# Another layout for the bf16 copy of W1, an earlier start of its cast, and the heads' query scores by single banks

### What does this kernel compute?

```python
q, k, v = x @ Wq + bq, x @ Wk + bk, x @ Wv + bv        # per head
pattern = softmax(where(causal, q k^T / 8, -100000.0))
x = layernorm(x + (pattern v) Wo + bo)
probs = softmax(x @ w_router); sel = argmax(probs); wgt = probs[sel]
for e in range(8):
    out += (sel == e) * wgt * (relu(x @ w1[e] + b1[e]) @ w2[e] + b2[e])
x = layernorm(x + out)
```

### Which lines change?

The bf16 copy of W1 becomes 32 pieces of 128 partitions x 16 KB, each in the order in which its SBUF slot holds it. A piece is loaded by one DMA, where four were issued. The cast is made by pieces, four DMAs each with rows of 256 elements (1024 before); eight pieces are cast from when Wv is in, the others where all were. Loads of W1 wait for the cast of their piece. In the scores by queries each head's bank has its own pair of semaphores, its own matmuls (the causal mask behind them) and its own reduction.

```diff
+EARLY_CASTS = 8
+IN_BANK = [[q, sum(1 for p in PIECES[:q] if p[0] == "S")] for q in range(NQ + 1)]
-    w1b_h = nc.dram_tensor("w1b", [EX, Dm, FF], BF16, kind="Internal")
+    w1b_h = nc.dram_tensor("w1b", [2 * NB, 128, 8 * KB], BF16, kind="Internal")
-    w1_p = w1b_h.ap().rearrange("e (dc p) f -> dc p e f", p=128)
+    w1_p = w1_h.ap().rearrange("e (dc p) f -> dc p e f", p=128)
+    w1b_p = w1b_h.ap().rearrange("n p (e i f) -> n i p e f", e=8, i=4)
 def piece(n):
-            return [(W1g[n % RING][:, :, i, :], w1_p[4 * k + i][:, :, b * 256:(b + 1) * 256])
-                    for i in range(4)]
+            return ar[:, G + n % RING * 16 * KB:G + (n % RING + 1) * 16 * KB].bitcast(BF16), w1b_h[2 * b + k]
+    def cast(n):
+        return s_wc[n % 3], 64 * (n // 3 + 1)
 # GpSimd
+            def cast_w1(n):
+                if n >= 3:
+                    g.wait_ge(*cast(n - 3))
+                b, k = divmod(n, 2)
+                for i in range(4):
+                    g.dma_start(w1b_p[n, i], w1_p[4 * k + i][:, :, b * 256:(b + 1) * 256]
+                                ).then_inc(s_wc[n % 3], 16)
+            g.wait_ge(s_wvin, 80)
+            for n in range(EARLY_CASTS):
+                cast_w1(n)
             g.wait_ge(s_qk, 64)
...
-            for n in range(32):
-                q, e = divmod(n, 8)
-                if n >= 3:
-                    g.wait_ge(s_wc[n % 3], 16 * (n // 3))
-                g.dma_start(w1b_h[e, :, q * 1024:(q + 1) * 1024],
-                            w1_h[e, :, q * 1024:(q + 1) * 1024]).then_inc(s_wc[n % 3], 16)
+            for n in range(EARLY_CASTS, 2 * NB):
+                cast_w1(n)
 # SyncE
             for b in range(1, NB):
-                if b % 4 == 0:
-                    for i in range(3):
-                        s.wait_ge(s_wc[i], 16 * len(range(i, 2 * b + 8, 3)))
+                s.wait_ge(*cast(2 * b))
...
+                s.wait_ge(*cast(2 * b + 1))
                 s.wait_ge(s_u, NPASS * b)
                 weights(4 * b + 1)
 # TensorE, score_piece
                 for hh in range(2):
                     p0 = 64 * hh
+                    t.wait_ge(s_s1free[hh], IN_BANK[q][hh])
                     mm = t.matmul(ps[:, hh, 0:w], ...)
...
-                mm.then_inc(s_s1, 1)
+                    mm.then_inc(s_s1[hh], 1)
 # VectorE, piece_max
-                v.reduce_max(stq[:, tq % 2, :, pc], ps[:, 0:2, 0:w], AX.X).then_inc(s_s1free, 1)
+                for hh in range(2):
+                    v.wait_ge(s_s1[hh], IN_BANK[q][hh] + 1)
...
+                        v.reduce_max(stq[:, tq % 2, hh, pc:pc + 1], ps[:, hh, 0:w], AX.X
+                                     ).then_inc(s_s1free[hh], 1)
```

More of the change, by code:

```diff
@@ L215, in piece @@
         if k < 2:
-            return [(W1g[n % RING][:, :, i, :], w1_p[4 * k + i][:, :, b * 256:(b + 1) * 256])
-                    for i in range(4)]
-        return [(W2g[n % RING], w2_p[:, :, 2 * b + k - 2, :])]
+            return ar[:, G + n % RING * 16 * KB:G + (n % RING + 1) * 16 * KB].bitcast(BF16), w1b_h[2 * b + k]
+        return W2g[n % RING], w2_p[:, :, 2 * b + k - 2, :]
     def loaded(n):
@@ L223, in loaded @@
         if n % 4 < 2:
-            return s_w1[n % RING], 64 * sum(m % 4 < 2 for m in before)
+            return s_w1[n % RING], 16 * sum(m % 4 < 2 for m in before)
         return s_w2[n % RING], 16 * sum(m % 4 >= 2 for m in before)
+    def cast(n):
+        return s_wc[n % 3], 64 * (n // 3 + 1)
     def sem(name):
@@ L241, in build_nc @@
     s_qk, s_qkev, s_v, s_vev = sem("qk_mm"), sem("qk_ev"), sem("v_mm"), sem("v_ev")
-    s_s1, s_s1free, s_red, s_mfin = sem("s1_mm"), sem("s1_read"), sem("s1_red"), sem("max_fin")
+    s_s1, s_s1free = [sem("s1_mm0"), sem("s1_mm1")], [sem("s1_read0"), sem("s1_read1")]
+    s_mfin = sem("max_fin")
     s_s2, s_exp, s_av = sem("s2_mm"), sem("exp"), sem("av_mm")
@@ L362, in _ @@
             g.wait_ge(s_bst, 16)
-            for n in range(32):
-                q, e = divmod(n, 8)
-                if n >= 3:
-                    g.wait_ge(s_wc[n % 3], 16 * (n // 3))
-                g.dma_start(w1b_h[e, :, q * 1024:(q + 1) * 1024],
-                            w1_h[e, :, q * 1024:(q + 1) * 1024]).then_inc(s_wc[n % 3], 16)
+            for n in range(EARLY_CASTS, 2 * NB):
+                cast_w1(n)
             def weights(n):
-                for dst, src in piece(n):
-                    g.dma_start(dst, src).then_inc(s_w2[n % RING], 16)
+                dst, src = piece(n)
+                g.dma_start(dst, src).then_inc(s_w2[n % RING], 16)
             g.wait_ge(s_omm, 16)
@@ L426, in _, with weights @@
                 s.dma_start(xst[:, k % 2, :], x_t[k]).then_inc(s_xin[k % 2], 16)
+            def weights(n):
+                dst, src = piece(n)
+                s.dma_start(dst, src).then_inc(s_w1[n % RING], 16)
             s.wait_ge(s_qk, 64)
@@ L434, in _ @@
             s.dma_start(b1c[0:40, 0, :], bhl_h[:, 0:256]).then_inc(s_b1[0], 16)
-            for i in range(3):
-                s.wait_ge(s_wc[i], 16 * len(range(i, 8, 3)))
             for n in range(2):
-                for dst, src in piece(n):
-                    s.dma_start(dst, src).then_inc(s_w1[n], 16)
+                s.wait_ge(*cast(n))
+                weights(n)
             for k in range(16):
@@ L447, in _ @@
                     s.dma_start(xr[:, (k + 2) % 4, :], x_t[k + 2]).then_inc(s_rx[(k + 2) % 4], 16)
-            def weights(n):
-                for dst, src in piece(n):
-                    s.dma_start(dst, src).then_inc(s_w1[n % RING], 16)
             s.wait_ge(s_omm, 16)
@@ L483, in score_piece @@
                 g, c = GROUPS[gi]
-                t.wait_ge(s_s1free, q)
                 if kind == "M":
+                    for hh in range(2):
+                        t.wait_ge(s_s1free[hh], IN_BANK[q][hh])
                     if gi >= 8:
@@ L490, in score_piece @@
                                          Mb[:, gi % 2, i, :], identb[:, :])
-                    mm.then_inc(s_s1, 1)
+                    mm.then_inc(s_s1[0], 1)
                     return
@@ L501, in score_piece @@
                                   tile_position=(p0, 0))
[L502 to L509, removed]
+                    for m in range(2 if pc == g else 0):
+                        mm = t.matmul(ps[:, hh, w - 128 + 64 * m:w - 64 + 64 * m],
+                                      maskQ[p0:p0 + 64, m, :], eye64[p0:p0 + 64, :],
+                                      start=False, stop=(m == 1), tile_position=(p0, 0))
+                    mm.then_inc(s_s1[hh], 1)
             def scores(x):
@@ L515, in scores @@
                 if d == 0:
-                    t.wait_ge(s_s1free, M_AT[gi] + 1)
+                    t.wait_ge(s_s1free[0], M_AT[gi] + 1)
                 for i in range(2):
@@ L623, in _ @@
                     values(x)
-            t.wait_ge(s_s1free, NQ)
+            for hh in range(2):
+                t.wait_ge(s_s1free[hh], IN_BANK[NQ][hh])
             t.wait_ge(s_wo, 16)
@@ L810, in piece_max @@
                 g, c = GROUPS[gi]
-                v.wait_ge(s_s1, q + 1)
                 if kind == "M":
+                    v.wait_ge(s_s1[0], q + 1)
                     if gi >= NMR:
                         v.wait_ge(s_s2, 2 * (LAST[gi - NMR] + 1))
-                    v.tensor_copy(mrow[:, gi % NMR, :], psb[0][:, 0:512]).then_inc(s_s1free, 1)
+                    v.tensor_copy(mrow[:, gi % NMR, :], psb[0][:, 0:512]).then_inc(s_s1free[0], 1)
                     return
@@ L818, in piece_max @@
                 if gi >= 2 and tq == 0 and pc == 0:
[L819 to L823, removed]
-                v.reduce_max(stq[:, tq % 2, :, pc], ps[:, 0:2, 0:w], AX.X).then_inc(s_s1free, 1)
-                if pc == g:
-                    v.wait_ge(s_s1free, q + 1)
+                    v.wait_ge(s_s1[0], M_AT[gi - 2] + 1)
+                for hh in range(2):
+                    v.wait_ge(s_s1[hh], IN_BANK[q][hh] + 1)
+                    if g == 0:
+                        v.reduce_max(Mb[:, gi % 2, tq, 64 * hh:64 * hh + 1], ps[:, hh, 0:w], AX.X,
+                                     negate=True).then_inc(s_s1free[hh], 1)
+                    else:
+                        v.reduce_max(stq[:, tq % 2, hh, pc:pc + 1], ps[:, hh, 0:w], AX.X
+                                     ).then_inc(s_s1free[hh], 1)
+                if g > 0 and pc == g:
+                    for hh in range(2):
+                        v.wait_ge(s_s1free[hh], IN_BANK[q][hh] + 1)
                     v.reduce_max(Mb[:, gi % 2, tq, 0:128:64], stq[:, tq % 2, :, 0:g + 1], AX.X,
```

### What does the profiler show before the change?

One profiled execution on the slowest core, in us unless ns is written; L12 is line 12 of the kernel. 1 busy time (PEld: TensorE's weight loads), 2 busy tenths in 40 slices (PEclk: granted clock), 3 DMA queues, 4 the chain that ended last, 5 costly groups with the idle time before them and its releaser, 6 DMA issues.

```text
span 2419.9 us, 36674 instructions; the slowest of 8 cores (2362.4 to 2419.9 us)
## 1 busy us (share of the span) xinstructions
PE 1648.6 (68%) x11537; PEld 832.9 (34%) x11537; DVE 1028.3 (42%) x1159; ACT 682.4 (28%) x1320; POOL 143.2 (6%) x172
## 2 busy tenths in 40 slices
PE   0999666676777773634877966776677856775684
PEld 0444333333323331223334423443344423442341
DVE  1113666666666631331432443234332433243247
ACT  2332344544454441211122201221122102210224
POOL 3000300000000000004000000000000000000002
PEclk9999889989999996867889988898888978898896
DMA  9100499988899999487365457545765467446633
GB/s 161 61 27 1 83 103 113 102 107 117 111 113 111 108 141 163 145 164 220 70 119 97 100 105 140 99 87 98 137 120 91 93 116 122 84 92 122 106 70 139
DMA packets 224620, 263.86 MB, mean 109 GB/s; under 512 B 6466, under 2 KB 144338, under 8 KB 224394
## 3 DMA queue, kind: packets, MB, share of 16 engines
q0 software_dynamic: 81232, 164.60, 45.3%
q1 hardware_dynamic: 143218, 96.90, 19.3%
HBM read 382.99 MB, written 88.49 MB: 195 GB/s over the span
## 4 chain that ended last, share of the span: by engine, by line
PE 34%; SPq 28%; DVE 15%; DMA 14%; issue 6%; another core or an unknown queue 1%; ACT 1%; POOL 1%; DVEq 0%; ACTq 0%; POOLq 0%
SPq L451 22%; PE ps L691 12%; DVE arena L824 10%; DMA arena<-w1b 6%; SPq L464 6%; DMA arena<-x 5%; PE ps L591 5%; PE ps L499 4%; PE ps L603 2%; DMA arena<-wv 2%; PE ps L733 2%; PE ps L557 1%; PE ps L742 1%; PE ps L563 1%
## 5 line engine op out<-in xcount | busy, mean ns | idle before, releaser
L1034 DVE SCALAR_TENSOR_TENSOR arena<-ps,arena 128x1024 f32<-128x1024 f32 (+1 forms) x368 | 471.9, 1284 | 757.0 <-PE ps L769 512.8
L691 PE MATMUL ps<-arena 128*128 x3072 | 542.2, 320 | 120.5 <-DMA arena<-w1b 57.5
L1165 ACT ACTIVATE arena<-ps 128x256 bf16<-128x256 f32 x368 | 141.4, 384 | 1025.7 <-PE ps L733 996.9
L691 PEld LDWEIGHTS ps<-arena 128*128 128x128 bf16 x3072 | 299.6, 100 | 316.6 <-issue 213.4
L824 DVE TENSOR_REDUCE arena<-ps 128x2 f32<-128x1024 f32 (+3 forms) x288 | 314.6, 1092 | 153.8 <-PE ps L499 103.3
L1086 ACT ACTIVATE arena<-ps 128x1024 bf16<-128x1024 f32 (+1 forms) x320 | 269.0, 892 | 327.5 <-PE ps L538 168.7
L769 PE MATMUL ps<-arena 128*128 128x512 bf16 x448 | 138.4, 450 | 222.2 <-DMA arena<-w 196.4
L499 PE MATMUL ps<-arena 64*128 64x512 bf16 (+3 forms) x640 | 121.7, 368 | 151.2 <-DVE arena L824 137.8
L769 PEld LDWEIGHTS ps<-arena 128*128 128x128 bf16 x448 | 42.0, 108 | 313.6 <-issue 295.4
L1170 ACT COPY arena<-ps 128x256 bf16<-128x256 bf16 x368 | 135.0, 367 | 19.5 <-PE ps L742 10.0
L499 PEld LDWEIGHTS ps<-arena 64*128 64x128 bf16 x640 | 38.7, 94 | 263.2 <-issue 262.8
(11 more groups left out here) (161 smaller groups left out, 1257.8 us busy)
## 6 DMA issues: line engine op xcount, KB each, us to landing
w1b<-w POOLq DMA_DIRECT2D x32, 2048.0 KB, 58.4
arena<-w1b SPq DMA_DIRECT2D x128, 512.0 KB, 17.8
arena<-w POOLq DMA_DIRECT2D x32, 2048.0 KB, 29.9
arena<-x SPq DMA_DIRECT2D x32, 512.0 KB, 5.0
x1d<-arena SPq DMA_DIRECT2D x16, 512.0 KB, 8.4
x1bd<-arena SPq DMA_DIRECT2D x16, 256.0 KB, 9.6
arena<-wq POOLq DMA_DIRECT2D x4, 512.0 KB, 16.8
arena<-wk POOLq DMA_DIRECT2D x4, 512.0 KB, 30.5
```

Of the source, the lines that this page charges most:

```text
L691: mm = t.matmul(out, lhsT, cols, start=begin, stop=end)
L1034: v.scalar_tensor_tensor(rows, ps[:, 4 + 2 * (m % 2):6 + 2 * (m % 2), :].rearrange("p a b -> p (a b)"), weight, rows, ALU.mult, ALU.add).t ...
```

### How fast was the old version?

| | |
|---|---|
| median of 3 runs | 2420.75 us (2392.57 to 2433.14) |
| profiled execution | 2421.66 us, span 2419.9 us |
| busy in the span | TensorE 1648.6 (68%), VectorE 1028.3 (42%), ScalarE 682.4 (28%), GpSimd 143.2 (6%) |
| chain that ended last | TensorE 34%, SyncE's DMA queue 28%, VectorE 15%, DMA 14% |
| of it, by line | SyncE's queue L451 22%, VectorE L824 10%, DMA of w1b 6%, SyncE's queue L464 6% |
| DMA queue q0 (GpSimd's) | 81232 packets, 164.60 MB, 45.3% of 16 engines |
| DMA queue q1 (SyncE's) | 143218 packets, 96.90 MB, 19.3% of 16 engines |

### What did the forecast say?

It took waits to bound the kernel: TensorE for reductions and W2, POOL for casts. 2420 - 80 (attention) - 30 (projection) + 10 (QKV) - 195 (experts) = 2125, stated as 2120 us, range 2040 to 2250.

### Did it help?

Run time went down by 12.3%.

The changed kernel takes 2117.81 us (median of four, 2096.9 to 2178.18) against 2426.94 us for the kernel before beside it: ratio 0.8771, 95% interval 0.8575 to 0.8967. The forecast was 2120 us. Some executions of both kernels were disturbed; the ratios leave them out, the medians do not.

The account below looks back on a forecast made before the run.

Parts of the forecast that it names:

- 195 were counted: Expert stage: 13 us saved in each block, 195 us over 15 blocks.
- 100 were: Stages before the experts: attention saves 80 us, the projection 30, and QKV loses 10.
- 13 us per block: Expert blocks of 79 us: W2 lands some 10 us sooner and up's wait of about 3 us for W1 goes.
- a fraction of the packets: Expert blocks: one contiguous load of a W1 piece takes far fewer packets, so W2 lands some 10 us sooner.
- Attention, 80 us: Attention: one bank fills while the other is read; about 320 pieces fall from 1.94 to about 1.4 us, saving 80.
- 1.38 forecast: Attention, VectorE: two half reductions of 0.69 us take 1.38, some 0.15 more per piece than one whole.
- the 30 counted: Projection: casts end earlier, so its x loads stop waiting, saving 30 us.
- A quarter under QKV: QKV stage: a quarter of the casts runs under it, losing perhaps 10 us to slower x loads.
- not 100: Casts: they should end 100 us earlier, a piece costing about the same, at worst some 1.3 times.
- casts at 48 us a piece: Slower case: short packets cost most of what long ones do, so 24 pieces end at 1454 us.
- the case that was to end at 2570 us: POOL's W2 loads and gathers stand behind late casts; kernel takes about 2570 us; chance of slower 0.03.

### Why was the prediction right, and where it was not?

The main cause of the gain is that a piece of W1 is read from one contiguous stretch of DRAM, in long runs. Put into the kernel before by itself, with the old copy, casts and scores (a load then brings as much of W1, but not the block's own numbers), that load brought 2424.07 us down to 2136.65; the whole change takes 2117.81. An expert block fell from 78.5 to 59.7 and 59.6 us in the two.

**The time.** 2120 us was forecast and 2117.81 measured. The direction and the place of the gain were foreseen; that the two times lie so close is luck, since two errors cancel: the expert stage gave 273 us where 195 were counted, and attention, the projection and QKV together 50 where 100 were.

**Where the block stood.** The forecast read from one block's timeline that down waited for W2, delayed by W1's loads beside it, and up briefly for W1. That held. TensorE's waits for weights fell from 240.3 to 8.7 us (medians of the eight cores; on the slowest core of each trace from 196.4 for W2 and 57.5 for W1 to 35.3 in all), and W2's landing from 29.9 to 20.0 us, with W2's own loads unchanged.

**The size, 13 us per block.** This term was too small: 18.9 was measured. It was taken from one block (12 us of wait for W2, 3 for W1) and then rounded down. From block 1 to 14, medians of the eight cores, TensorE stood 16.9 us a block for weights before and 0.6 after, which is 16.4 of the 18.9. The other 2.5 the forecast did not count: TensorE was busy with the same matmuls for 55.9 us of a block before and 53.4 after, while its granted clock rose from a mean of 0.87 to 0.99 of 2.4 GHz in blocks in which it stood less.

**The reason, "a fraction of the packets".** That fewer packets would be what helps named the smaller part. With as many short packets as before (512 B, four DMAs a piece), only read from a contiguous piece, a block took 66.7 us: 11.8 of 18.9 us come from the place, 7.1 from the longer packets. The changed kernel with four DMAs of 4 KB runs for each piece took 60.6 us a block, so the number of issues is at most 1 us of it. In the 12 us after a block's first W1 loads began, the DMA engines moved 95 GB/s beside the old loads and were partly idle; with packets of the same size from a contiguous piece they were nearly full and moved 195. In the old copy the runs of a piece lie 8 KB apart from partition to partition and 8 MB apart from expert to expert. The Trainium skill, "DMA: Bandwidth & Descriptors", section "Latency and other measured facts", reports that copies of tiles with 16 KiB for each partition fall to half their rate when the pitch from partition to partition is 4 or 8 MiB, and advises padding the pitch or laying tiles out contiguously. The runs here agree that the contiguous layout cures a slow load, but the old copy is not that case: its 8 MB lie between experts, not between partitions, and its runs are 512 B. Which pitch did the harm, and whether padding would do, was not tried.

**Attention, 80 us.** Half of it came: 38. VectorE's part was priced well (two halves took 1.29 us, 1.38 forecast, where the whole took 1.23), and TensorE's wait for it fell from 137.8 to 44.2 us. What the sum left out is that the two heads' matmuls, on 64 rows of the array each, ran side by side: in the kernel before (start, us, instruction)

```profile
603.79 0.39 PE L499 MATMUL ps<-arena 64*128 64x512 bf16 x2 [0.61 <-DVE arena L824]
```

two take 0.39 us, and in the kernel after, where each waits for its own bank, one takes

```profile
601.97 0.37 PE L514 MATMUL ps<-arena 64*128 64x512 bf16 x1
```

0.37. The 640 of them occupied 183.4 us where they had occupied 121.7 (busy, mean ns | idle before; the kernel after):

```profile
L514 PE MATMUL ps<-arena 64*128 64x512 bf16 (+3 forms) x640 | 183.4, 364 | 58.4 <-DVE arena L839 44.2
```

The Trainium skill, "TensorE: Matmul & The Clock Gate", section "Part 3: Packing small matmuls — row/col tiling", says that matmuls in different row groups run concurrently; the pair of 0.39 us agrees. Over the whole stage, medians of the eight cores, TensorE's waits for VectorE fell by 100 us (184 to 84), its busy time grew by 36 (436 to 472), and idle time behind no semaphore grew by 25 (2 to 27): that makes the 38 to within 1 us. With the banks alone put into the kernel before, beside the old casts, the first two came to 82 and 465, the third to 4, and attention fell by 67: of the 30 us between the two kernels 23 are that idle time, which comes with the casts by pieces. It falls into a few long stands; on the slowest core after, three of them (us, times, longest) are

```profile
PE ps L537 <- issue: 15.3, 3, 8.3
```

Of the 45 such stands over 1 us on the eight cores, 43 end 1.2 to 1.6 us after a 16 KB load on the instruction queue has landed; TensorE instructions taken at even steps start within 1.6 us of one in 10% of cases. That points to TensorE standing for its own instructions. The stands add up to 24 us a core in the changed kernel and 7 to 16 in the other kernels with casts by pieces, against 2 or 3 in the kernel before and with the banks alone. That the casts' packets make these loads late fits this, but is not shown by itself.

**Passing on.** The forecast added what attention and the projection (26 us of the 30 counted) save. They are tied by the casts: the projection's x loads queue beside whatever of them is left. With the banks alone put into the kernel before, attention saved 67 us, the projection lost 55 (VectorE's waits for x grew from 121.9 to 168.2 us), and no gain was settled: 2457.46 us against 2419.24.

**The casts.** A quarter under QKV was forecast to cost 10 us there and did cost 14; the last was issued 60 us earlier, not 100, since a piece of short packets takes longer: with no early start, first issue to last landing came to 26.5 us a piece, where the kernel before took 21.3. That the early start was worth far more than the 30 us counted shows only without it: then (new copy, scores by queries as before) the last cast is issued at 1115 us, VectorE waits 234.3 us for x where 62.8 were left, and the kernel takes 2275.99 us for 2139.15. The early casts pay for the cast's own slowing.

**The other side.** The forecast feared casts at 48 us a piece. They came to about 24, from 318 to about 904 us for 24 pieces, so the case that was to end at 2570 us did not arise.

### What carries over to other kernels?

When a load that a stage waits for lands late, look at who else uses the DMA engines in that time, and at their rate: here engines that were partly idle and moved 95 GB/s while a queue was occupied pointed at the source of the other load, and a contiguous source moved 195. If a weight is rewritten in DRAM anyhow, write it in the order in which it will be read; here that was worth 11.8 us of a block and the longer runs 7.1, one DMA in place of four at most 1. The slower writing must be given an earlier start. Before two operations that fill a pair of banks are given separate waits, look whether they ran side by side.

### What did the hardware show that was not expected?

- The 143218 packets on SyncE's queue took 19.3% of 16 engines over 2419.9 us (52 ns each) when W1's came from scattered rows, and 17.1% over 2144.6 us (41 ns) with contiguous pieces.
- The order in which a cast writes DRAM matters as well. Ordered so that each cast DMA wrote 4 KB together for a partition, in place of 512 B every 2 KB, the last cast was issued at 835 us, where the two kernels with the other order had 876 and 881, and QKV, attention and the projection together took 943.5 us, where those took 989.0 and 988.2 (one profiled execution each). That run loaded W1 in short packets and lost the gain again in the experts; a copy in that order, loaded in long runs, was not tried.
- In attention TensorE stood up to 12.5 us at a time until a load on the instruction queue had landed (the changed kernel; up to 4.3 us in the kernel before).
